# Token biases from three small matmuls, and attends of two layers with hi beside lo, in a four-layer cross attention

## The chip, the cores and the metric

One Trainium2 chip, all eight NeuronCores, one program on each: core b computes batch element b, and no core talks to another. The time is in device microseconds of the slowest core. Each core has TensorE (PE, matmuls out of SBUF into PSUM), VectorE (DVE), ScalarE (ACT), GpSimd (POOL) and SyncE (SP, which here only issues loads). Engines run their own instruction lists and wait for each other on semaphores.

## The reference

A state x of (8, 112, 256) goes through four cross attentions over one context of (8, 375, 512). Layers 0, 1 and 3 have 16 heads of 64; layer 2 has an RMS norm in front, 16 query heads of 16 and 4 key/value heads. For layers 0, 1 and 3:

```python
q = hidden_states @ Wq                       # 112 x 1024
k = encoder_hidden_states @ Wk               # 375 x 1024
v = encoder_hidden_states @ Wv
logits = jnp.einsum('bhqd,bhkd->bhqk', q, k) * HEAD_DIM ** (-0.5)
col_bias = jnp.zeros((HW, T), logits.dtype)
col_bias = col_bias.at[:, token_indices_A].set((-SUPPRESS * (1.0 - mask_A))[:, None])
col_bias = col_bias.at[:, token_indices_B].set((-SUPPRESS * (1.0 - mask_B))[:, None])
probs = jax.nn.softmax(logits + col_bias, axis=-1)
out = jnp.einsum('bhqk,bhkd->bhqd', probs, v)  # then heads side by side
out = out @ Wo + bo + residual
```

So in four of the 375 columns of the logits, those of two tokens A and two tokens B, a bias of -20 (1 - mask) of the row is set; B overwrites A, and a negative index counts from the end.

## The kernel before, in words

Keys and values of all layers depend on the context alone, so they are computed along the way as fill for PE. Each of the three big layers is cut into four quarters (units u = 0 to 11) of four heads: a unit is two keys pieces (128 columns of Wk against the context, 376 wide) and three values pieces (125 rows of the context against 256 columns of Wv). Precision comes from splitting: every operand of the large products is written as hi + lo, each of type fp32r, and three products are summed, hi hi, hi lo and lo hi (`PASSES`, `three` at L350). ACT rounds the hi part out of PSUM or out of the raw weights, DVE subtracts to get the lo part (`low`, L669), and for weights POOL does the subtraction (L845).

Heads go in pairs n = 0 to 31 (eight per layer). The steps of a pair are: *scores* (six matmuls of 376 columns, L468, or four in layer 2, L461); DVE adds the bias, stores and takes the row's extreme in one pass for each head (L728); ACT exponentiates and sums (L592); DVE takes the reciprocal (L734) and scales head 0 (L738), and head 1 is scaled by DVE too, or by POOL (L866) in the layers where `POOL_NORM` is 1; *transpose* (six PE transposes, L483, into one PSUM bank per head); ACT and DVE split the transposed probabilities into pT_hi and pT_lo; *attend* (L486), which in the big layers is `three` over 3 chunks of tokens: nine matmuls whose weights are 128 columns of v_hi or v_lo (two heads of 64) and whose moving operand is pT of both heads, 224 columns; only the blocks in which the head of v and the head of pT agree are used, and ACT copies one of them to oT, DVE the other (L752). *output* multiplies oT with Wo (L525) and adds up in one bank over the layer. After a layer DVE adds the residual (L760), and the *turn* transposes x for the next layer's queries (L419); into layer 2 the RMS norm lies between.

The order is written out by hand. `order()` makes one list `ORDER` of steps, which every engine walks: for each layer, pair by pair, scores n, transpose n - 1, attend n - 1 or n - 2 (`LAGS`), output, and after every such step as many fill pieces as a digit of `FILL` says; `QUERY_SLOTS` says after which scores the later quarters of the queries come, and `OUT_LATE` the order of attend and output at a layer's end. The scores have one bank per head, the attend has a single bank (`ps_pv`), and the pieces a ring of two.

The token biases are made on DVE in 7 steps per layer (`token_bias`, L674) of up to 375 elements on 112 rows, by comparing a row of column numbers with the indices, which are loaded 112 times over: three steps for layer 0 at once, four among the first pieces, and those of the other two layers one by one after the attends 0 to 13. SP issues the load of x and the first query weights, then masks and tokens (L323, L324), then the four parts of the context with the first key weights (L326), then the rest.

Of the kernel before, what the change touches and what calls it, by code (L numbers as in the profile page):

```python
# [21 lines left out]
F32 = mybir.dt.float32  # L22
# [13 lines left out]
BIAS_STEPS = 7  # L36
EARLY_STEPS = 3
# [39 lines left out]
def writes_by(layer):  # L77
# [21 lines left out]
def pool_heads(n):  # L99

    return sum(POOL_NORM[i // PAIRS] for i in range(n))

# [53 lines left out]
NUMBER = {piece: m for m, piece in enumerate(PIECES)}  # L156

# [26 lines left out]
def program(nc, io, out):  # L184
    with ExitStack() as ctx:
# [3 lines left out]
        def split(name, shape):  # L189
# [15 lines left out]
        v = split("v", [TK, RING, TCH, QW])  # L205
# [3 lines left out]
        pT = split("pT", [TK, 2, TCH, 2, S])  # L209
# [7 lines left out]
        masks = sb("masks", [S, 2])  # L217
# [7 lines left out]
        neg_bias = [sb("neg_bias0", [S, T])[:]] + [ctx_raw[0:S, i, 0:T] for i in range(2)]  # L225
        col = sb("col", [S, T])
        chosen = [sb(f"chosen{i}", [S, T]) for i in range(2)]

        no_bias = chosen[0]
        tok_i = sb("tok_i", [S, 12], I32)  # L230
        tok = sb("tok", [S, 12])
        wrap = sb("wrap", [S, 12])
        gain = sb("gain", [S, 2])
# [13 lines left out]
        ps_s, ps_t, ps_p, ps_pv, ps_o = bank[0:2], bank[2:4], bank[4:6], bank[6], bank[7]  # L247

        names = """dma_masks dma_rows dma_ctx0 dma_ctx1 dma_ctx2 dma_ctx3 dma_x_wq dma_wk0 dma_wk1 dma_wv0 dma_wv1 dma_wq0 dma_wq1 dma_wo0 dma_wo1
            dma_wk2 dma_wq2 dma_wo2 dma_out  # L250
            pe_p pe_s pe_t pe_pv pe_wo
            act_ctx act_wk act_wv act_wk2 act_p act_exp act_t act_o act_root
            dve_ctx dve_p dve_wv dve_max dve_inv dve_norm dve_t dve_o dve_acc dve_step dve_table dve_ms dve_xn
# [14 lines left out]
        def output_rows(n, e):  # L268

            if n // PAIRS != 2:  # L270
                return slice(e * HD, (e + 1) * HD)
            g = 2 * (n % 2) + e
            return slice(g * GROUP_ROWS, (g + 1) * GROUP_ROWS)

# [20 lines left out]
        def _(sp):  # L295
# [27 lines left out]
            sp.dma_start(masks[:], io["masks"]).then_inc(sems["dma_masks"], 16)  # L323
            sp.dma_start(tok_i[:], io["tokens"]).then_inc(sems["dma_masks"], 16)  # L324
# [24 lines left out]
        def _(pe):  # L349
# [122 lines left out]
            def transpose(n):  # L472
                for e in range(2):

                    if e == 1 and POOL_NORM[n // PAIRS]:
                        pe.wait_ge(sems["pool_norm"], pool_heads(n + 1))
                    else:
                        pe.wait_ge(sems["dve_norm"], 2 * n - pool_heads(n) + e + 1)

                    if n:  # L480
                        pe.wait_ge(sems["dve_t"], 2 * (n - 1) + e + 1)
                    for t in range(TCH):
# [476 lines left out]
```

## Time and profile before

| | |
|---|---|
| median of 3 runs | 229.67 us (229.58 to 230.16) |
| the profiled execution's own time | 229.34 us |
| its spans, cores 0 to 7 | 225.1, 227.1, 225.6, 226.7, 226.7, 226.5, 226.2, 225.2 us |
| granted clock of TensorE | 0.998 to 1.000 |
| busy: PE, DVE, ACT, POOL (core 3) | 96%, 69%, 57%, 37% |
| moved by DMA | 22 MB, mean 98 GB/s |

The page is of core 3; the answers below are of core 1, the slowest. An engine's busy share is an average over stages, and matmuls are pipelined, so two ways of reading are used for PE: the stretches, which give busy time between two points, and the chain of waits, whose pieces have the true distance from one group of instructions to the next. A group "x9" of 1.01 us means nine matmuls at 0.112 us each, though a single one is shown with a mean of 285 ns.

### The profile page before, as it was taken

To read this page: it belongs to the slowest core of one execution; us is meant where nothing else is said; L and a number is where in the kernel's file an instruction comes from. 1 tells how busy PE (TensorE), PEld (TensorE's weight loads), DVE (VectorE), ACT (ScalarE), POOL (GpSimd) and SP (SyncE) were. 2 spreads that over 40 slices of the span, in tenths; PEclk is the share of its full clock that TensorE was granted. 3 is DMA by queue.
4 is the path that set the end of the run, shared out by engine and by line. 5 is a ranking of instruction groups with operands and counts; after the bars stand their busy time and mean duration, and the time that the engine had idled before them with its cause. 6 is when DMAs were issued, how large, how long until landed. Compare 5 with 4: busy or idle time off the path is not lost.

```text
span 226.7 us, 4428 instructions; the slowest of 8 cores (225.1 to 227.1 us)
## 1 busy us (share of the span) xinstructions
PE 218.4 (96%) x1538; PEld 194.2 (86%) x1538; DVE 157.0 (69%) x460; ACT 128.3 (57%) x336; POOL 83.6 (37%) x117
## 2 busy tenths in 40 slices
PE   5899999999999999999999999999999899999994
PEld 5568999899899998899988898888888799888792
DVE  0637588974799435758668865598898259778981
ACT  2344577763766324479557456379676327546660
POOL 1016556844356131149957250027772600000000
PEclk9999999999999999999999999999999999999999
DMA  5999999963201971002523303000000000000000
GB/s 101 253 319 318 265 252 308 325 231 97 93 18 74 253 228 77 4 0 95 186 93 95 93 0 93 4 0 3 0 0 1 3 0 4 0 0 3 0 0 20
DMA packets 8292, 22.16 MB, mean 98 GB/s; under 512 B 880, under 2 KB 3808, under 8 KB 7888
## 3 DMA queue, kind: packets, MB, share of 16 engines
q1 hardware_dynamic: 8272, 21.90, 32.1%
q8 instruction: 12, 0.20, 0.3%
q14 instruction: 8, 0.07, 0.1%
HBM read 21.78 MB, written 0.11 MB: 97 GB/s over the span
## 4 chain that ended last, share of the span: by engine, by line
PE 88%; DVE 4%; DMA 2%; issue 2%; ACT 2%; POOL 1%; SPq 1%; DVEq 0%; ACTq 0%
PE bank L357 52%; PE bank L483 10%; PE bank L468 7%; PE bank L525 5%; PE bank L407 4%; PE bank L365 4%; DMA first<-in_ctxT_wk 2%; PE bank L500 2%; PE bank L461 1%; DVE pT_lo L669 1%; PE bank L432 1%; PE bank L379 1%; POOL probs L866 1%; ACT pT_hi L549 1%; ACT probs L592 1%
## 5 line engine op out<-in xcount | busy, mean ns | idle before, releaser
L845 POOL TENSOR_TENSOR wv_lo<-wv_raw,wv_hi 128x256 fp32r<-128x256 f32 (+1 forms) x46 | 34.3, 776 | 32.0 <-ACT wv_hi L549 32.0
L357 PE MATMUL bank<-wv_hi,ctxT_hi 128*125 128x256 f32 (+1 forms) x140 | 42.0, 300 | 0.1
L845 POOL TENSOR_TENSOR wk_lo<-wk_raw,wk_hi 128x256 fp32r<-128x256 f32 (+1 forms) x45 | 33.6, 777 | 22.2 <-ACT wk_hi L549 22.1
L357 PE MATMUL bank<-wv_lo,ctxT_hi 128*125 128x256 f32 (+1 forms) x140 | 39.6, 283 | 0.0
L357 PE MATMUL bank<-wv_hi,ctxT_lo 128*125 128x256 f32 (+1 forms) x140 | 39.6, 283 | 0.0
L592 ACT ACTIVATE probs<-probs,neg_max 112x375 f32<-112x375 f32 x64 | 38.2, 605 | 0.0
L549 ACT ACTIVATE pT_hi<-bank 125x336 fp32r<-125x336 f32 x64 | 25.5, 446 | 16.3 <-PE bank L483 16.3
L357 PE MATMUL bank<-ctxT_hi,wk_hi 128*128 128x376 f32 x92 | 32.7, 355 | 0.0
L669 DVE TENSOR_TENSOR pT_lo<-bank,pT_hi 125x336 fp32r<-125x336 f32 x64 | 29.6, 501 | 3.7 <-ACT pT_hi L549 3.5
L357 PE MATMUL bank<-ctxT_lo,wk_hi 128*128 128x376 f32 x92 | 30.8, 335 | 0.0
L357 PE MATMUL bank<-ctxT_hi,wk_lo 128*128 128x376 f32 x92 | 30.7, 333 | 0.0
L483 PEld LDWEIGHTS bank<-ident,probs 112*125 112x125 f32 x192 | 24.2, 188 | 7.4 <-issue 5.1
L483 PE MATMUL bank<-ident,probs 112*125 112x112 f32 x192 | 29.2, 285 | 0.9 <-POOL probs L866 0.8
L866 POOL TENSOR_TENSOR probs<-probs,row_inv 112x375 f32<-112x375 f32 x16 | 13.0, 811 | 42.0 <-DVE row_inv L734 42.0
L357 PEld LDWEIGHTS bank<-wv_hi,ctxT_hi 128*125 128x125 f32 x140 | 26.0, 186 | 2.2 <-issue 1.8
L669 DVE TENSOR_TENSOR kT_lo<-bank,kT_hi 128x376 fp32r<-128x376 f32 x24 | 13.0, 547 | 20.1 <-ACT kT_hi L549 19.9
L738 DVE TENSOR_SCALAR probs<-probs,row_inv 112x375 f32<-112x375 f32 x48 | 25.7, 535 | 1.7
L357 PEld LDWEIGHTS bank<-wv_lo,ctxT_hi 128*125 128x125 f32 x140 | 26.1, 186 | 0.1
L549 ACT ACTIVATE v_hi<-bank 125x256 fp32r<-125x256 f32 x36 | 13.7, 381 | 21.8 <-PE bank L357 20.3
L357 PEld LDWEIGHTS bank<-wv_hi,ctxT_lo 128*125 128x125 f32 x140 | 26.0, 186 | 0.0
L549 ACT ACTIVATE kT_hi<-bank 128x376 fp32r<-128x376 f32 x24 | 11.6, 483 | 24.9 <-PE bank L357 24.8
L669 DVE TENSOR_TENSOR v_lo<-bank,v_hi 125x256 fp32r<-125x256 f32 x36 | 15.1, 422 | 14.1 <-ACT v_hi L549 11.8
(97 smaller groups left out, 448.2 us busy)
## 6 DMA issues: line engine op xcount, KB each, us to landing
wv_raw<-in_wv SPq DMA_DIRECT2D x11, 512.0 KB, 4.5
wk_raw<-in_wk SPq DMA_DIRECT2D x11, 512.0 KB, 6.2
wo<-in_wo SPq DMA_DIRECT2D x3, 1024.0 KB, 13.6
x_wq<-in_wq SPq DMA_DIRECT2D x2, 1024.0 KB, 10.2
first<-in_ctxT_wk SPq DMA_DIRECT2D x4, 316.0 KB, 6.9
x_wq<-in_wq SPq DMA_DIRECT2D x1, 768.0 KB, 12.2
wv_raw<-in_wv_wide SPq DMA_DIRECT2D x1, 640.0 KB, 5.6
rows_in<-in_rows SPq DMA_DIRECT2D x1, 560.0 KB, 18.0
```

What stands on the lines that cost most here:

```text
L357: last = nc.tensor.matmul(dst, lhs(a, c), rhs(b, c), start=(i == 0), stop=(i == total - 1))
L365: last = nc.tensor.matmul(piece_bank(NUMBER[("keys", 0, p)])[:, 0:TP], wk_first[:, c, p * P:(p + 1) * P], ctx_raw[:, c, :], start=(c == 0) ...
L407: last = nc.tensor.matmul(dst[:, p * S:(p + 1) * S], wq[:, i % 2, c, first:first + P], x[:, c, :], start=(c == 0), stop=(c == CC - 1))
L468: last = nc.tensor.matmul(ps_s[e][0:S, 0:TP], qT[a][half(e), u % QUARTERS, p, :], kT[b][half(e), u % RING, p, :], start=(a == b), stop=(a ...
L483: last = nc.tensor.transpose(ps_t[e][0:TK, t * S:(t + 1) * S], probs[:, n % HELD, e, t * TK:(t + 1) * TK], ident[0:S, 0:S])
L525: nc.tensor.matmul(ps_o[0:S, 0:C], oT[:, w % 2, :], weights, start=first, stop=(i == PAIRS - 1)).then_inc(sems["pe_wo"], 1)
L549: return nc.scalar.activation(dst, src, ACT.Copy, scale=scale)
L592: nc.scalar.activation(probs[:, n % HELD, e, :], probs[:, n % HELD, e, :], ACT.Exp, bias=neg_max[:, n % HELD, e:e + 1], scale=-1.0, accum_ ...
L669: return nc.vector.tensor_tensor(dst, src, hi.bitcast(F32), ALU.subtract)
L738: nc.vector.tensor_scalar(probs[:, n % HELD, e, :], probs[:, n % HELD, e, :], row_inv[:, n % HELD, e:e + 1], None, ALU.mult).then_inc(sems ...
L845: return nc.gpsimd.tensor_tensor(dst, raw, hi.bitcast(F32), ALU.subtract)
L866: nc.gpsimd.tensor_tensor(probs[:, n % HELD, 1, :], probs[:, n % HELD, 1, :], row_inv[:, n % HELD, 1:2].to_broadcast([S, T]), ALU.mult).th ...
```

## The change

- **Attend of layers 0 and 1** (`ATTEND` "dve"). v is kept with each head's 64 hi columns beside its 64 lo columns, and pT with hi beside lo for each head, so one matmul of 128 weight columns and 224 moving columns gives all four products of one head and one chunk. An attend is 2 heads x 3 chunks = 6 matmuls. The product lo lo is left unused. DVE sums the two halves of the upper 64 rows (`tensor_reduce` into `summed`) and adds the lower 64 rows' first half, head by head, into oT; ACT has no part in it. Layers 2 and 3 stay as they are but for the layout of pT.
- **Token biases.** Two tensors of 96 rows are loaded from ACT's queue: for each layer and each of hi and lo, four rows with a token index, those that overwrite it, and the mask. DVE makes a one-hot row of each (nothing where it is overwritten) and the factor 20 (mask - 1) split in hi and lo; three matmuls of 32 rows and 376 columns, put after the first query piece and the warm-up on PE, give the three biases, which ACT copies to SBUF. The 21 steps of `token_bias` go; POOL clears `no_bias`.
- **Who scales.** `NORM` says it by head: in layer 0 ACT scales head 0, DVE head 1; in layers 1 and 2 DVE head 0, POOL head 1; in layer 3 DVE both.
- **Order.** `FILL`, `QUERY_SLOTS` and `OUT_LATE` have new digits.

```diff
-    {"queries2": "00", "scores": "11112010", "transpose": "00000000", "attend": "00000100", "output": "0001", "turn": "1"},
+    {"queries2": "10", "scores": "01112000", "transpose": "00001010", "attend": "00001000", "output": "0001", "turn": "1"},
...
-QUERY_SLOTS = ((-1, -1, 1), (-1, 0, 0), (-1,), (-1, 0, 0))
+QUERY_SLOTS = ((-1, -1, 0), (-1, 0, 1), (0,), (-1, 0, 2))
-OUT_LATE = (0, 1, 1, 1)
-POOL_NORM = (0, 1, 1, 0)
+OUT_LATE = (1, 1, 1, 1)
+NORM = (("act","dve"),("dve","pool"),("dve","pool"),("dve","dve"))
+ATTEND = ("dve","dve","plain","plain")
...
-            sp.dma_start(masks[:], io["masks"]).then_inc(sems["dma_masks"], 16)
-            sp.dma_start(tok_i[:], io["tokens"]).then_inc(sems["dma_masks"], 16)
...
+            def token_bias():
+                pe.wait_ge(sems["dve_bias"], 1)
+                for i in range(3):
+                    rows = slice(32 * i, 32 * (i + 1))
+                    last = nc.tensor.matmul(BIAS_BANKS[i][0:S, 0:TP], gain_parts[rows], one_hot[rows], start=True, stop=True)
+                last.then_inc(sems["pe_bias"], 1)
...
+                        for e in range(2):
+                            for t in range(TCH):
+                                last = nc.tensor.matmul(ps_pv[:, products(e)], v[:, u % RING, t, (2 * p + e) * P:(2 * p + e + 1) * P],
+                                                        pT[:, n % 2, t, e].rearrange("p part s -> p (part s)"), start=(t == 0), stop=(t == TCH - 1))
...
+            act.dma_start(tok_i[:], io["tokens"]).then_inc(sems["dma_masks"], 16)
+            act.dma_start(masks[:], io["masks"]).then_inc(sems["dma_masks"], 16)
...
+                nc.vector.tensor_reduce(summed[:, n % 2], ps_pv[0:HD, 0:4 * S].rearrange("p (e part s) -> p e s part", e=2, part=2),
+                                        op=ALU.add, axis=AX.X).then_inc(sems["dve_sum"], 1)
+                dve.wait_ge(sems["dve_sum"], attended_by(n + 1, "dve"))
+                for e in range(2):
+                    last = nc.vector.tensor_tensor(oT[half(e), w % 2, :], ps_pv[HD:P, products(e, 1)], summed[:, n % 2, e], ALU.add)
+                last.then_inc(sems["dve_o"], 1)
...
+                own = tok[:, 0:1]
+                step_done(nc.vector.tensor_scalar(wrap[:, 1:4], tok[:, 1:4], own, None, ALU.is_equal))
+                step_done(nc.vector.tensor_reduce(wrap[:, 0:1], wrap[:, 1:4], op=ALU.max, axis=AX.X))
+                step_done(nc.vector.scalar_tensor_tensor(own, wrap[:, 0:1], float(2 * T), own, ALU.mult, ALU.add))
+                nc.vector.tensor_scalar(one_hot, col, own, None, ALU.is_equal).then_inc(sems["dve_step"], 1)
...
-                    if step[1] < 2 * BIAS_STEPS:
-                        token_bias(1 + step[1] // BIAS_STEPS, step[1] % BIAS_STEPS)
```

What stands in the engines' rows at three places. First the attend of pair 0. On PE, before, between the last queries of layer 0 and the scores of pair 2:

```order
L407 MATMUL bank<-x_wq 128x112 x4
L357 MATMUL bank<-pT_hi,v_hi 128x224
L357 MATMUL bank<-pT_lo,v_hi 128x224
L357 MATMUL bank<-pT_hi,v_lo 128x224
L357 MATMUL bank<-pT_hi,v_hi 128x224
L357 MATMUL bank<-pT_lo,v_hi 128x224
L357 MATMUL bank<-pT_hi,v_lo 128x224
L357 MATMUL bank<-pT_hi,v_hi 128x224
L357 MATMUL bank<-pT_lo,v_hi 128x224
L357 MATMUL bank<-pT_hi,v_lo 128x224
L468 MATMUL bank<-kT_hi,qT_hi 112x376 x2
L468 MATMUL bank<-kT_lo,qT_hi 112x376 x2
```

and now, with the end of a values piece ahead and the next piece behind:

```order
L378 MATMUL bank<-wv_hi,ctxT_hi 125x256
L378 MATMUL bank<-wv_lo,ctxT_hi 125x256
L378 MATMUL bank<-wv_hi,ctxT_lo 125x256
L540 MATMUL bank<-pT,v 128x224 x6
L378 MATMUL bank<-wv_hi,ctxT_hi 125x256
L378 MATMUL bank<-wv_lo,ctxT_hi 125x256
L378 MATMUL bank<-wv_hi,ctxT_lo 125x256
```

Nine matmuls have become six. On DVE the same place, before (the lo part of the pair's probabilities, the scaling of pair 1, a values and a queries piece, the copy to oT, and a bias step):

```order
L669 TENSOR_TENSOR pT_lo<-bank,pT_hi 125x3x112 x2
L734 RECIPROCAL row_inv<-row_sum 112x1
L738 TENSOR_SCALAR probs<-probs,row_inv 112x375
L734 RECIPROCAL row_inv<-row_sum 112x1
L738 TENSOR_SCALAR probs<-probs,row_inv 112x375
L669 TENSOR_TENSOR v_lo<-bank,v_hi 125x256
L672 SCALAR_TENSOR_TENSOR qT_lo<-bank,qT_hi 128x224
L752 COPY oT<-bank 64x112
L679 TENSOR_SCALAR chosen<-col,tok 112x375
```

and now:

```order
L725 TENSOR_TENSOR pT<-bank,pT 125x3x112 x2
L774 RECIPROCAL row_inv<-row_sum 112x1 x2
L778 TENSOR_SCALAR probs<-probs,row_inv 112x375
L725 TENSOR_TENSOR v<-bank,v 125x4x64
L797 TENSOR_REDUCE summed<-bank 64x224
L801 TENSOR_TENSOR oT<-bank,summed 64x112 x2
L725 TENSOR_TENSOR v<-bank,v 125x4x64
```

The copy and the bias step are gone, the reduction and two adds have come, and one of the two scalings is ACT's.

Second, PE at the start of the program, before (warm-up, first queries, warm-up, first keys of context and weights unsplit, first values):

```order
L348 UNCONDITIONAL_BRANCH
L393 MATMUL bank<-ident 128x128 x5
L407 MATMUL bank<-x_wq 128x112 x4
L393 MATMUL bank<-ident 128x128
L365 MATMUL bank<-first 128x376 x8
L379 MATMUL bank<-wv_raw,first 125x256 x4
```

and now:

```order
L369 UNCONDITIONAL_BRANCH
L414 MATMUL bank<-ident 128x128 x5
L436 MATMUL bank<-x_wq 128x112 x4
L414 MATMUL bank<-ident 128x128
L421 MATMUL bank<-pT 112x376 x3
L386 MATMUL bank<-first 128x376 x8
L436 MATMUL bank<-x_wq 128x112 x4
L400 MATMUL bank<-wv_raw,first 125x256 x4
L436 MATMUL bank<-x_wq 128x112 x4
```

The three bias matmuls stand ahead of the first keys, and two more query pieces (L436) stand before and behind the first values.

Third, DVE near the end of layer 2, from the bias pass of pair 22's scores to the copy of pair 20, before:

```order
L728 ISA probs,neg_max<-bank,chosen 112x375
L728 ISA neg_max 112x1
L728 ISA probs,neg_max<-bank,chosen 112x375
L728 ISA neg_max 112x1
L669 TENSOR_TENSOR v_lo<-bank,v_hi 125x256
L734 RECIPROCAL row_inv<-row_sum 112x1
L738 TENSOR_SCALAR probs<-probs,row_inv 112x375
L734 RECIPROCAL row_inv<-row_sum 112x1
L669 TENSOR_TENSOR pT_lo<-bank,pT_hi 125x3x112 x2
L752 COPY oT<-bank 32x112
```

and now, up to the pass of pair 23:

```order
L768 ISA probs,neg_max<-bank,no_bias 112x375
L768 ISA neg_max 112x1
L768 ISA probs,neg_max<-bank,no_bias 112x375
L768 ISA neg_max 112x1
L725 TENSOR_TENSOR pT<-bank,pT 125x3x112 x2
L774 RECIPROCAL row_inv<-row_sum 112x1
L778 TENSOR_SCALAR probs<-probs,row_inv 112x375
L774 RECIPROCAL row_inv<-row_sum 112x1
L794 COPY oT<-bank 32x112
L725 TENSOR_TENSOR kT_lo<-bank,kT_hi 128x376
L768 ISA probs,neg_max<-bank,no_bias 112x375
```

The values piece that lay between the scores and the scaling is gone from there, and a keys piece has come behind the copy.

## Rows read from the trace of the kernel before

**Rows 1.** The list of cores: span and granted clock.

```profile
core 0: 225.1 us, clock 0.999
...
core 1: 227.1 us, clock 0.998
```

**Rows 2.** The page: each engine's busy us, share and instructions.

```profile
PE 218.4 (96%) x1538; PEld 194.2 (86%) x1538; DVE 157.0 (69%) x460; ACT 128.3 (57%) x336; POOL 83.6 (37%) x117
```

**Rows 3.** Layers 0 and 1, core 1: stretch, length, then each engine's busy us.

```profile
24.00:80.50 56.50, 56.47 (x419) 52.46 (x417) 43.04 (x117) 34.69 (x86) 30.54 (x41) 1.00 0.58 189
...
94.00:137.50 43.50, 43.48 (x320) 39.99 (x321) 31.57 (x90) 26.89 (x71) 26.52 (x36) 1.00 0.22 76
```

**Rows 4.** The chain of waits of core 1: start, us, what.

```profile
31.41 1.44 PE bank L357 x12
...
33.73 1.01 PE bank L357 x9
...
83.89 2.07 PE bank L357 x12
...
152.97 0.68 PE bank L500 x6
```

**Rows 5.** Groups of instructions on DVE, core 1: shapes, count, busy us, mean ns.

```profile
L669 DVE TENSOR_TENSOR kT_lo<-bank,kT_hi 128x376 fp32r<-128x376 f32 x24 | 13.1, 547 | 20.6 <-ACT kT_hi L549 20.4
...
L669 DVE TENSOR_TENSOR v_lo<-bank,v_hi 125x256 fp32r<-125x256 f32 x36 | 15.1, 421 | 14.1 <-ACT v_hi L549 11.9 <-ACT v L549 2.0
...
L752 DVE COPY oT<-bank 64x112 f32<-64x112 f32 x24 | 6.7, 278 | 3.0 <-PE bank L357 2.3
...
L738 DVE TENSOR_SCALAR probs<-probs,row_inv 112x375 f32<-112x375 f32 x48 | 26.3, 548 | 1.7
...
L689 DVE TENSOR_SCALAR chosen<-chosen,gain 112x375 f32<-112x375 f32 x3 | 2.0, 655 | 0.1
```

**Rows 6.** Groups of instructions on ACT, core 1.

```profile
L549 ACT ACTIVATE oT<-bank 64x112 f32<-64x112 f32 x24 | 6.1, 255 | 11.2 <-PE bank L357 11.1
```

**Rows 7.** The chain at the end of layer 1.

```profile
137.05 0.43 PE bank L525 x2
...
137.51 0.67 PE bank L525 x2
...
140.38 0.38 PE bank L419 x2
```

**Rows 8.** The chain in layer 2.

```profile
152.33 0.65 PE bank L483 x6
...
153.65 0.53 PE bank L461 x4
...
166.53 1.63 PE bank L357 x12
...
178.18 0.66 PE bank L525 x2
```

**Rows 9.** The first microseconds in order of time, core 1: start, us, engine, line.

```profile
1.44 0.56 SPq L323 DMA_DIRECT2D masks<-in_masks  x1
...
2.50 1.84 SPq L326 DMA_DIRECT2D first<-in_ctxT_wk  x4
...
5.44 0.17 DVE L792 TENSOR_SCALAR gain<-masks 112x2 f32<-112x2 f32 x1 [3.53 <-DMA tok_i<-in_tokens]
...
8.33 8.39 PE L365 MATMUL bank<-first 128*128 128x376 f32 x16 [0.81 <-DMA first<-in_ctxT_wk]
```

**Rows 10.** Stretches in the start: PE, PEld, DVE, ACT, POOL, clock, DMA share, GB/s.

```profile
3.50:4.00 0.50, 0.50 (x3) 0.23 (x2) 0.00 (x0) 0.00 (x0) 0.00 (x0) 1.00 1.00 308
...
5.50:6.00 0.50, 0.50 (x4) 0.50 (x4) 0.43 (x3) 0.00 (x0) 0.00 (x0) 1.00 0.80 81
```

**Rows 11.** Weight loads of the first keys in order of time, core 1.

```profile
14.13 0.34 PEld L365 LDWEIGHTS bank<-first 128*128 128x128 f32 x1 [0.29 <-issue]
...
14.66 1.45 PEld L365 LDWEIGHTS bank<-first 128*128 128x128 f32 x5 [0.19 <-issue]
```

More of the change, by code:

```diff
@@ L35 @@
 SUPPRESS = 20.0
[L36 to L37 removed]
+BIAS_ROWS = 96
+NOWHERE = T
 KV_HEADS, HD2 = 4, 16
@@ L223, in program @@
         table = sb("table", [S, 3])
[L225 to L233, printed above, removed]
+        neg_bias = [sb(f"neg_bias{i}", [S, T]) for i in range(3)]
+        no_bias = sb("no_bias", [S, T])
+        tok_i = sb("tok_i", [BIAS_ROWS, 4], I32)
+        tok = sb("tok", [BIAS_ROWS, 4])
+        wrap = sb("wrap", [BIAS_ROWS, 4])
+        early = pT[0:BIAS_ROWS].rearrange("p i t e part s -> p (i t e part s)")
+        one_hot, gain_parts, gain_hi = early[:, 0:TP], early[:, TP:TP + S], early[:, TP + S:TP + 2 * S]
+        gain, col = probs[0:BIAS_ROWS, 2, 0, 0:S], probs[0:BIAS_ROWS, 1].rearrange("s e t -> s (e t)")[:, 0:TP]
         ident = sb("ident", [P, P])
@@ L273, in output_rows, with products, by_head, value_heads @@
             return slice(g * GROUP_ROWS, (g + 1) * GROUP_ROWS)
+        def products(e, parts=2):
+            return slice(e * 2 * S, (e * 2 + parts) * S)
+        def by_head(src):
+            return src.rearrange("p (h d) -> p h d", d=HD)
+        def value_heads(u, t, part):
+            if ATTEND[BIG[u // QUARTERS] if u < 2 * QUARTERS else 3] == "plain":
+                return by_head(v[:, u % RING, t, part * QW:(part + 1) * QW])
+            return v[:, u % RING, t].rearrange("p (h part d) -> p h part d", part=2, d=HD)[:, :, part]
         def half(e):
@@ L576, in piece @@
                     u, t = which
-                    last = copy(v[HI][:, u % RING, t, :], src[0:TK, 0:QW])
+                    last = copy(value_heads(u, t, HI), by_head(src[0:TK, 0:QW]))
                     if u == V2_UNIT:
@@ L621, in _ @@
                 elif kind == "attend":
-                    attended(step[1])
+                    if ATTEND[step[1] // PAIRS] == "plain":
+                        attended(step[1])
                     if step[1] == 2 * PAIRS - 1:
@@ L707, in piece @@
                     u, t = which
-                    last = low(v[LO][:, u % RING, t, :], src[0:TK, 0:QW], v[HI][:, u % RING, t, :])
+                    last = low(value_heads(u, t, LO), by_head(src[0:TK, 0:QW]), value_heads(u, t, HI))
                     if u == V2_UNIT:
@@ L898, in _ @@
                     scored = None
-                if step[0] == "scores" and POOL_NORM[step[1] // PAIRS]:
+                if step[0] == "scores" and "pool" in NORM[step[1] // PAIRS]:
                     scored = step[1]
@@ L914, in twice, with bias_rows @@
     return np.concatenate([w, w], axis=-1)
+def bias_rows(indices, mask_a, mask_b):
+    tokens = np.full((BIAS_ROWS, 4), NOWHERE, np.int32)
+    masks = np.ones((BIAS_ROWS, S), np.float32)
+    for i, ((a0, a1), (b0, b1)) in enumerate(indices):
+        rows = ((a0, b0, b1), (a1, b0, b1, a0), (b0,), (b1, b0))
+        for part in (HI, LO):
+            for k, row in enumerate(rows):
+                tokens[32 * i + 16 * part + k, 0:len(row)] = row
+                masks[32 * i + 16 * part + k] = mask_a if k < 2 else mask_b
+    return {"tokens": tokens, "masks": masks}
 def kernel(**inputs):
```

128 lines of the change are left out of this document (69 added, 59 removed), and 6 rows, old and new, of the table FILL.

## The prediction

> **What bounds the kernel now.** First the list of cores: the spans run from 225.1 to 227.1 us [rows 1], and the slowest core sets the time, so I read core 1. The profiled execution took 229.34 us, 2.2 more than core 1's span, and the median of the runs shown is 229.67. The page says who works: TensorE (PE) is busy 96% of the span [rows 2], and the chain that ended last runs over PE nearly all the way. The table of stretches then shows that this is so in every layer: layer 0 (24 to 80.5 us) and most of layer 1 (94 to 137.5) are PE from end to end, with VectorE (DVE) at 43.04 of 56.5 and 31.57 of 43.5; layers 2 and 3 have idle PE, which the chain shows below. DVE's busy time is the second thing to read in these rows [rows 3]. So what leaves PE in layers 0 and 1 is worth its full price as long as DVE, with 13.5 and 11.9 us free there, does not take over.
>
> **The attends.** Step by step from the chain of waits: an attend of layers 0, 1 and 3 is nine matmuls of 224 columns and takes 1.01 us on PE; layer 2's attend is six matmuls of the same 224 columns and takes 0.68 [rows 4]. The new attend of layers 0 and 1 is again six of 224 columns, with the halves of v side by side in the 128 weight columns. Nothing but the count differs, so I price it at 0.68: 16 pairs x 0.33 = **5.3 us off PE**. From one side the saving could be 0 (if putting hi beside lo cost what it saves; layer 2's rows speak against it), from the other 16 x 3 x 0.12 = 5.8, at the pitch of the 256-column matmul (1.44 / 12) [rows 4].
>
> **What DVE gets.** Per pair one copy of 64x112 (0.278 us) goes, and a sum over the hi and lo of the probabilities (64 partitions, 448 elements read) and two adds of 64x112 come. No such sum is in the trace. The nearest rows: 256 and 376 elements out of PSUM take 0.421 and 0.547, about 1.05 ns an element, so 448 make 0.62 [rows 5]. Bounds: 0.42 (no more than the 256-element pass) and 1.25 (twice the slope, for a read with a stride). I take 0.62, and 0.27 for each add, with 0.05 for the wait between: 1.2 in place of 0.28, **+0.9 us per pair**, 14.4 in all. Against it stand the token biases that leave DVE, 14 steps inside layers 0 and 1 at about 0.6 (0.655 in the row; about 8 us) [rows 5], and in layer 0 the scaling of head 0, 8 x 0.55 [rows 5], which ACT takes over. DVE then has 43.0 - 4.6 - 4.4 + 7.2 = 41.2 us of 53.8 in layer 0, and 31.6 - 4.0 + 7.2 = 34.8 of 40.8 in layer 1: 77 and 85%. It stays under PE on average, but not everywhere. ACT gives up 16 copies at 0.255 [rows 6] and gets 8 scalings, put at DVE's 0.55: nothing, since ACT is free 21.8 of 56.5 us there [rows 3].
>
> **Where the longer path shows.** One PSUM bank holds the products, so the next attend and the output wait for DVE's last add, 0.9 us later than now. With fill between (0.43 + 1.44 or more) it is covered; at the end of layer 1 it is not. There the last attend ends at 137.05, one output covers 0.43, the last one starts at 137.51, and DVE's chain to the turn at 140.38 follows [rows 7]. All of it shifts: **+0.9**. In layer 0 the attend follows its transposes after one values piece (1.44) in three steps, while ACT and DVE need about 1.6 for two passes each, a little under DVE's 376-element one of 0.547, the second of DVE's behind the first of ACT's: +0.15 each. In layer 1 pair 13 has no fill, as before, but DVE has 0.9 more and PE 0.33 less in it; and the transposes of pair 15 have 1.1 us less above them (one keys piece, 2.07, for two values pieces, 2.88, and a shorter attend). Together **+0.8** (bounds 0 and 2.5).
>
> **Layers 2 and 3: the order of fill.** The change moves pieces forward: layer 3 loses two (2.07 + 1.44), layer 2 gains one, layer 0 gains one, layer 1 trades a values for a keys piece. PE's sum stays. Only idle time counts. From 166.53 to the output that starts at 178.18 and ends at 178.84 PE has 2 x 1.63 + 3 x 0.65 + 4 x 0.68 + 0.53 + 3 x 0.43 = 9.75 us of work in 12.3 [rows 7, 8]: 2.5 idle, the latency of the last pairs of layer 2. Between the scores of pair 22 and the last output, now two keys pieces (4.1) stand where two values pieces (2.9) stood, and ACT's exponentials of pair 22 no longer queue behind v9.1. **-1.2** (bounds -2.5 and 0). In layer 3 pair 24 has less under it and only two fewer pieces feed PE: **+0.6** (bounds 0 and 2.5).
>
> **The start.** The two small loads leave the sync queue, so the first context part is issued at 1.44, in the place of the masks, instead of 2.50 [rows 9]. Before, the rate fell from 308 to 81 GB/s while the DMA engines stayed 0.80 to 1.00 busy [rows 10]: small packets. The new loads have 96 rows each, and run beside x_wq instead of ahead of the context. PE gets three matmuls that wait for DVE: DVE's chain after the masks land (5.4 before, 4.5 to 5.4 now) is six small steps of 0.21 (0.17 in the row and a gap of 0.04), 0.42 for one_hot (as the 256-element pass of rows 5), and 0.75 for three 112-element steps: ready at 6.9 to 7.8. PE is through with its warm-up by 7.5 (8.33 less the idle 0.81). The three take 3 x 0.17 at the pitch of the high rate (2.07 / 12) and about 1.0 at the low one. So the keys start at about 8.5 instead of 8.33, a loss of 0.2; but there is PE's clock: the weight loads of L365 come every 0.63 us (0.34 and 0.29 idle) up to 14.13, then every 0.29 (1.45 for five) [rows 11], the levels of 1.2 and 2.4 GHz, though the column of the granted clock prints 1.00 throughout. PE had stood idle for 0.81 us just before 8.33 [rows 9]. Cores 0 and 1 differ by 2.0 us at the end [rows 1], and that difference is made here: from the first scores on they keep step. If PE works through, the slowest core may rise sooner, by up to 3 us, worth 1.5. Also two query pieces now lie before the values that wait for wk's landing. Sum for the slowest core **-0.8** (bounds -2.5 and +0.8).
>
> On the start a rule of the Trainium skill is weighed. The row shows one queue issuing all, with 1.06 us of issue between the masks and the context. The Trainium skill, "DMA: Bandwidth & Descriptors", section "Issuing engines are not separate DMA queues", says that loads of different engines end on the same 16 DMA engines and interleave, so that spreading them saves only the issuer's time. By the rule alone the context gains nothing once the engines are full, and the 43 KB of masks come off its share: the start would give 0 to +0.2 rather than -0.8, and the time 0.8 to 1.0 more than forecast. By the row the engines are full of small packets there, and these no longer stand ahead.
>
> **Sum.** -5.3 + 0.9 + 0.8 - 1.2 + 0.6 - 0.8 = -5.0; 229.34 - 5.0 = 224.3, and with part of the 0.33 by which the median of the runs lies above, 224.5.
>
> **Rivals.** (a) More comes: the clock of the slowest core rises early (-2.5 instead of -0.8) and layer 2 loses 2.5 of idle time. 224.5 - 1.7 - 1.3 = 221.5. For it: the spread of rows 1; against: eight cores each have to be lucky. (b) DVE takes part of it back: the reduction costs 1.25 and the layer-1 steps without fill expose it, 8 x 0.25 there, 1.0 more at T-to-attend places, and 0.5 at the turn: about +3, 227.4. For it: 85% in layer 1, in program order; against: 11.9 us free now. (c) Slower: the same mechanism past its point. Free DVE time per pair is 6.0 / 8 = 0.75 in layer 1 and 12.6 / 8 = 1.6 in layer 0. Only if the attend on DVE costs x more than I say, with 8(x - 0.75) + 8(x - 1.6) above 5.2, so x over 1.5, is the change slower; at 1.7 it is 8.4 back, 232.9. That asks for 5 ns an element against 1.05 in rows 5. (d) The merged attend takes 1.01 as before, since hi and lo side by side feed PE slower: 224.5 + 5.3 = 229.8, no change. Layer 2's 0.68 speaks against.
>
> **Chances.** Forecast 0.58 (its own range 222.6 to 226.0), (a) 0.16, (b) 0.18, (c) 0.04, (d) 0.04. A change of 0.3% (0.7 us) is what a measurement can tell. Faster: 0.58 + 0.16 + 0.18 = 0.92; within: 0.04; slower: 0.04. The range takes (a) and (b) nearly whole: 221.2 to 227.8.
>
> **What would show it.** Six matmuls of the new attend in 0.68 us; the reduction at 0.62 and the adds at 0.27 on DVE; layer 0's stretch shorter by 2.6 less small waits; the turn into layer 2 starting 3.3 to 3.5 us after the last attend of layer 1 plus 0.9; DVE's busy share near 85% in layer 1 and no PE wait on oT or probs over 0.5 us there; first scores of the slowest core before 23.4. Wrong it is if PE waits for DVE in layers 0 and 1 sum above 3 us, if the bias matmuls hold the keys beyond 9 us, or if an attend takes over 0.8.

## The result and the profile after

The changed kernel takes 227.69 us (median of 10 runs, 226.75 to 229.39) against 229.99 for the kernel before beside it (229.32 to 231.01): ratio 0.990, 95% interval 0.988 to 0.992. It is faster by 2.3 us; the forecast was 5, and 224.5 lies below every run. The profiled execution took 227.49 us. In some executions, of either kernel, two or more cores run at a much lower granted clock (mostly near 0.87) and take 17 us longer or more; the times and ratios here leave such executions out and the means over cores such cores, and the last two runs below, where nearly every execution was so, have only a mean over cores.

Not all of the 2.3 us lies in the cores' work. The time exceeds the span of the slowest core by 2.2 to 2.5 us in the kernel before (medians on three chips) and by 1.8 us in the changed kernel and all the variants of it that follow. So the slowest core's span gives about 1.6 to 1.9 of the 2.3, and 0.4 to 0.7 comes from outside the spans. The prediction had no term for that, and what causes it stays open.

The page, and the list of cores (span, granted clock), which answers to [rows 1, 2]:

```profile
span 225.7 us, 4287 instructions; the slowest of 8 cores (220.9 to 225.7 us)
PE 213.1 (94%) x1493; PEld 189.6 (84%) x1493; DVE 151.6 (67%) x468; ACT 129.7 (57%) x331; POOL 83.0 (37%) x118
core 1: 225.3 us, clock 0.992
...
core 3: 220.9 us, clock 1.000
core 4: 223.0 us, clock 0.998
core 5: 225.7 us, clock 0.992
```

PE is busy 5.3 us less (218.4 before), yet the span of the slowest core falls by 1.4. It is luck that this is the forecast sum of the attends to the tenth: the two pages are of different cores, and the one after contains work at a lower clock, as shown below. And the cores, which lay within 2.0 us, now lie within 4.8: core 3 fell from 226.7 to 220.9, core 1 only from 227.1 to 225.3 and core 5 from 226.5 to 225.7. So something happens on some cores.

The same span cut at the same four places (first scores, and the transposes with which the next layer starts), first of the kernel before, core 1; columns as in [rows 3]:

```profile
23.36:80.49 57.13, 57.10 (x424) 52.89 (x423) 43.18 (x118) 35.33 (x87) 30.54 (x41) 1.00 0.59 190
80.49:140.38 59.89, 59.70 (x434) 54.82 (x433) 41.13 (x119) 35.59 (x92) 28.20 (x39) 1.00 0.25 88
140.38:180.90 40.52, 38.81 (x277) 33.78 (x277) 29.83 (x94) 26.30 (x74) 18.54 (x25) 1.00 0.01 2
180.90:227.10 46.20, 42.88 (x326) 37.58 (x324) 32.66 (x104) 22.57 (x70) 0.00 (x0) 0.99 0.01 4
```

and of the changed kernel, core 5, with three short stretches of layer 0 behind them:

```profile
23.65:83.47 59.82, 57.59 (x412) 53.11 (x411) 39.73 (x118) 37.93 (x88) 31.35 (x43) 0.97 0.59 183
83.47:142.57 59.10, 57.58 (x412) 52.62 (x409) 42.14 (x128) 35.37 (x85) 29.48 (x41) 1.00 0.26 90
142.57:183.21 40.64, 39.77 (x289) 35.19 (x289) 30.16 (x95) 25.60 (x74) 16.32 (x22) 1.00 0.01 1
183.21:225.70 42.49, 39.57 (x302) 34.31 (x300) 31.32 (x102) 21.80 (x68) 0.00 (x0) 1.00 0.01 4
52.00:54.00 2.00, 1.87 (x12) 1.88 (x13) 1.62 (x6) 0.98 (x4) 0.44 (x1) 0.78 0.25 60
54.00:56.00 2.00, 2.00 (x9) 1.60 (x8) 0.64 (x4) 0.38 (x1) 0.00 (x0) 0.50 0.52 205
56.00:58.00 2.00, 2.00 (x14) 1.47 (x14) 1.19 (x4) 0.25 (x1) 0.00 (x0) 0.87 0.00 0
```

Layers 1 to 3 did as forecast or better. Layer 1: 59.9 to 59.1 (forecast: -2.64 + 0.9 + 0.35 + 0.63 for the traded piece = 59.1). Layer 2: 40.5 to 40.6 with one piece (1.44) more in it (forecast +0.24). Layer 3: -3.7, of which 3.5 is work moved out. Layer 0 is the failure: 57.1 should have become 56.4 (-2.64 + 0.45 + 1.44) and became 59.8. The start gave +0.3 (first scores at 23.65 after 23.36) instead of -0.8.

What happened in layer 0 is in three rows of core 5: two of ACT and one of PE in order of time, the idle time just before and its releaser in brackets:

```profile
44.47 0.47 ACT L587 ACTIVATE kT_hi<-bank 128x376 fp32r<-128x376 f32 x1
48.52 1.06 ACT L587 ACTIVATE wk_hi<-wk_raw 128x1024 fp32r<-128x1024 f32 x1 [3.58 <-DMA wk_raw<-in_wk]
52.13 0.93 PE L540 MATMUL bank<-pT,v 125*128 125x224 f32 x6 [2.23 <-DVE pT L725]
```

and in its chain:

```profile
34.11 14.39 DMA wk_raw<-in_wk
...
49.49 0.37 ACT v L587
...
50.23 0.54 DVE probs L768
50.77 0.46 DVE probs L768
51.24 0.84 DVE pT L725 x2
52.13 0.93 PE bank L540 x6
53.05 2.44 PE bank L378 x12
```

Read from the last row upwards: a values piece of 12 matmuls takes 2.44 us instead of 1.44 [rows 4], at a granted clock of 0.50 in the stretch above, the lower of the two levels (1.2 GHz for 2.4). Before the attend ahead of it PE stood idle for 2.23 us, waiting for DVE's halves of the probabilities. DVE waited for ACT, and ACT, which works in program order, stood 3.58 us at the splitting of the key weights of unit 4, with the copies of values and probabilities queued behind it. The weights were on their way for 14.4 us. In the kernel before, core 1, the same ACT instruction started without a wait:

```profile
46.06 1.06 ACT L549 ACTIVATE wk_hi<-wk_raw 128x1024 fp32r<-128x1024 f32 x1
```

Its load was issued at 34.27 and was 11.8 us on its way, so it landed in the moment in which ACT came to it. On the eight cores this load took 10.8 to 12.3 us before, and 12.7 to 14.7 us after the change.

It is issued at about the same time, but SyncE's queue shows what stands ahead of it. Before:

```profile
26.84 0.55 SPq L309 DMA_DIRECT2D wv_raw<-in_wv  x1
...
29.79 0.65 SPq L318 DMA_DIRECT2D wo<-in_wo  x1
34.27 0.33 SPq L300 DMA_DIRECT2D wk_raw<-in_wk  x1
```

and now:

```profile
28.02 0.55 SPq L332 DMA_DIRECT2D wv_raw<-in_wv  x1
...
30.80 0.81 SPq L341 DMA_DIRECT2D wo<-in_wo  x1
34.11 0.33 SPq L323 DMA_DIRECT2D wk_raw<-in_wk  x1
```

Ahead of the key weights of unit 4 stand six loads, two of them 1 MB each for layer 1, which starts at 83 us. The first of the six waits for a buffer and is now issued 1.2 us later, so more of them should still be on their way when the key weights are asked for (argued, not shown). ACT comes to its instruction at 44.94, 1.1 us sooner, and the load lands 2.4 us later (48.50 for 46.07). Together, a load that was just in time is 3.6 us late.

The wait varies over the cores. ACT waits 1.7 us on core 3, 2.2 to 3.1 on five cores, and 3.7 and 3.6 on cores 1 and 5. PE's wait follows from it: 2.3 and 2.2 us on cores 1 and 5 (and there the granted clock falls, on core 1 already to 0.90 in the stretch in which the wait ends), 1.0 to 1.8 on cores 0, 2, 4 and 6, less on cores 3 and 7. Cores 1 and 5 pay twice, the wait and about 1.7 us at the low clock (1.00 on the 12 matmuls alone), and the slowest core is the time of the kernel.

### The profile page after: what moved, and what is told of

Its sections match the earlier page's. It is cut to its first block, busy times and chain, and to the rows that moved or that the text cites. A ratio compares the mean times of both kernels' runs of the same rounds, so it can differ in the third digit from the quotient of the medians.

```text
span 225.7 us, 4287 instructions; the slowest of 8 cores (220.9 to 225.7 us)
## 1 busy us (share of the span) xinstructions
PE 213.1 (94%) x1493; PEld 189.6 (84%) x1493; DVE 151.6 (67%) x468; ACT 129.7 (57%) x331; POOL 83.0 (37%) x118
## 4 chain that ended last, share of the span: by engine, by line
PE 78%; DMA 12%; DVE 3%; issue 2%; SPq 2%; POOL 1%; ACT 1%
PE bank L378 43%; PE bank L512 10%; DMA wk_raw<-in_wk 6%; PE bank L497 6%; DMA x_wq<-in_wq 5%; PE bank L562 5%; PE bank L436 4%; PE bank L540 4%; PE bank L529 3%; PE bank L490 2%; POOL wk_lo L895 1%; SPq L347 1%; DVE probs L768 1%; PE bank L400 1%; ACT v L587 1%
## 5 line engine op out<-in xcount | busy, mean ns | idle before, releaser
L895 POOL TENSOR_TENSOR wv_lo<-wv_raw,wv_hi 128x256 fp32r<-128x256 f32 (+1 forms) x46 | 33.8, 764 | 26.6 <-ACT wv_hi L587 26.6
L895 POOL TENSOR_TENSOR wk_lo<-wk_raw,wk_hi 128x256 fp32r<-128x256 f32 (+1 forms) x45 | 33.0, 763 | 27.2 <-ACT wk_hi L587 27.2
L378 PE MATMUL bank<-wv_hi,ctxT_hi 128*125 128x256 f32 (+1 forms) x140 | 42.5, 304 | 0.1
L378 PE MATMUL bank<-wv_hi,ctxT_lo 128*125 128x256 f32 (+1 forms) x140 | 40.2, 287 | 0.0
L587 ACT ACTIVATE pT<-bank 125x336 fp32r<-125x336 f32 x64 | 25.4, 449 | 19.2 <-PE bank L512 18.9
L725 DVE TENSOR_TENSOR v<-bank,v 125x256 fp32r<-125x256 f32 (+1 forms) x39 | 15.7, 408 | 23.2 <-ACT v L587 22.8
L725 DVE TENSOR_TENSOR pT<-bank,pT 125x336 fp32r<-125x336 f32 x64 | 29.4, 501 | 1.7 <-ACT pT L587 1.6
L512 PE MATMUL bank<-ident,probs 112*125 112x112 f32 x192 | 28.6, 284 | 0.0
L587 ACT ACTIVATE v<-bank 125x256 fp32r<-125x256 f32 (+1 forms) x39 | 14.1, 369 | 23.8 <-PE bank L378 22.4
L768 DVE CUSTOM_DVE_ANT_0 probs<-bank,neg_bias 112x375 f32<-112x375 f32 x48 | 24.3, 543 | 2.4 <-PE bank L497 2.1
```

What stands on the lines that cost most here:

```text
L378: last = nc.tensor.matmul(dst, lhs(a, c), rhs(b, c), start=(i == 0), stop=(i == total - 1))
L512: last = nc.tensor.transpose(ps_t[e][0:TK, t * S:(t + 1) * S], probs[:, n % HELD, e, t * TK:(t + 1) * TK], ident[0:S, 0:S])
L587: return nc.scalar.activation(dst, src, ACT.Copy, scale=scale)
L725: return nc.vector.tensor_tensor(dst, src, hi.bitcast(F32), ALU.subtract)
L768: nc.vector.tensor_tensor_reduce(out=probs[:, n % HELD, e, :], in0=ps_s[e][0:S, 0:T], in1=bias, scale=1.0, scalar=3.0e38, op0=ALU.add, op1 ...
L895: return nc.gpsimd.tensor_tensor(dst, raw, hi.bitcast(F32), ALU.subtract)
```

## The experiments

Theory L: layer 0 lost the gain to the late key weights of unit 4, with the fall of the clock behind that wait. Rival V: the longer path over DVE took it back (rival (b) of the prediction). Rival G: holding back the loads would help any kernel. For the start, theory Q and its rivals are named at the runs. All are edits of the changed kernel where nothing else is said. The runs were taken on several chips; the kernel before ran beside each of them and took 229.24 to 230.08 us.

**The layer-1 loads later.**

```diff
-            layer_weights(1)
             for u in range(4, 2 * QUARTERS):
                 unit_weights(u)
+                if u == 5:
+                    layer_weights(1)
```

> The changed kernel, with the two 1 MB loads of layer 1 (wq and wo) issued after unit 5's loads instead of before unit 4's. Theory L (ScalarE waits in layer 0 for the raw key weights of unit 4, which land behind these 2 MB; VectorE, then PE wait, and PE falls to the low rate on the cores that wait longest): no DMA wait of wk_hi in layer 0, PE's 0.3 to 2.3 us before the attend of pair 3 or 4 gone, granted clock back to 0.998 or more on every core, time 3 us below the changed kernel, 224.5 to 225. Rival V (PE waits because VectorE's new attend path is long): the wait of PE stays, time as the changed kernel, 227.5.

Measured: 223.96 us (223.76 to 225.48), ratio 0.976 (0.973 to 0.978); 3.7 less than the changed kernel, and better than the 224.5 to 225 expected. In the profiled execution all spans lie between 221.1 and 222.0, the clock is 0.998 to 1.0, and ACT has no wait for wk_raw left. The mean over cores falls only from 223.2 to 221.6; the median of the slowest core from 225.9 to 222.2. Rival V falls: DVE's work is the same. The layers of its slowest core, core 7 (layers 0 and 1 in one row):

```profile
23.93:138.88 114.95, 113.41 (x820) 104.50 (x819) 82.52 (x246) 73.12 (x173) 60.68 (x84) 1.00 0.46 140
138.88:179.50 40.62, 39.74 (x289) 35.19 (x289) 30.17 (x95) 25.60 (x74) 16.33 (x22) 1.00 0.00 1
179.50:222.00 42.50, 39.59 (x303) 34.29 (x301) 31.31 (x102) 21.79 (x68) 0.00 (x0) 1.00 0.01 4
```

From the first scores to the end that is 198.07 us against 203.74 before: -5.7, where the prediction's terms behind the start add up to -4.2.

**The same loads later in the kernel before.** The same edit in the unchanged kernel.

> The kernel before, with the two 1 MB loads for layer 1 issued only behind the loads of unit 5. Theory L (in the changed kernel PE reaches the key weights of unit 4 before the DMA does): before the change these weights came just in time (ACT waited 0 to 0.5 us for wk_hi), so the later loads change nothing: 229.6 to 230.2. Rival G (holding back the two loads is a general gain, nothing to do with the change): the kernel before gains the same 3.7 us as the changed one, about 226.3.

Measured: 229.38 us against 229.24 beside it, ratio 1.000 (0.998 to 1.002). The place of the loads is worth nothing where they were in time, and 3.7 us where they are late. Rival G falls.

**Only plain attends.**

```diff
-ATTEND = ("dve","dve","plain","plain")
+ATTEND = ("plain","plain","plain","plain")
```

> The changed kernel with the attends of all layers as before: nine matmuls, two copies. Step of the prediction (an attend costs PE 0.33 us less, 16 times): PE does 5.3 us more work in layers 0 and 1. Theory L: in layer 0 most of its half, 2.6, vanishes in the wait for the load, and the clock does not fall, so the time is 1 to 2.5 us above the changed kernel, 228.7 to 230. If the attend's saving was real in full in both layers: 232. If it was not real: 227.5.

Measured: 229.81 us, ratio 1.001 (0.999 to 1.003): 2.1 more than the changed kernel by the times, 2.5 by the two ratios. With nine matmuls per attend PE and ACT come later to the key weights (ACT waits 0.6 us for wk_raw on core 5, up to 1.5 on the others, and PE's waits for the probabilities are at most 0.5), which hides most of the fault. So the attends are worth 2.1 to 2.5 where the load spoils them. Where it doesn't, the next run tells. The load itself is still slower than before: 13.1 us on its way on core 5, for 11.9 in the kernel before and 14.4 in the changed one. So part of its lateness comes with the new order or the new start, not with the attends.

**Plain attends, loads later.**

> The run with later layer-1 loads, with the attends of layers 0 and 1 as before (nine matmuls). With no load to wait for, the attend's saving should be there in full: 5.3 us of PE less the 0.9 at the turn, so 4.4 above the run with later loads alone, 228.4. If the attend was worth only what the changed kernel showed against its plain form (2.5): 226.5.

Measured: 229.12 us (ratio 0.997, 0.995 to 0.999), 5.2 more than with the new attends by the times, 4.8 by the ratios (expected 4.4), and 4.7 in the mean over cores. Its layers 0 and 1 on core 5:

```profile
24.17:82.72 58.55, 58.55 (x436) 54.55 (x435) 34.35 (x102) 39.74 (x96) 30.73 (x43) 1.00 0.57 181
82.72:143.76 61.04, 60.20 (x435) 55.26 (x433) 35.72 (x112) 36.59 (x93) 28.46 (x40) 1.00 0.30 92
```

119.6 us against 114.95: 4.6 of the 5.2 lie there. 16 x 0.33 = 5.3 less 0.9 at the end of layer 1 would be 4.4. It also shows what the rest of the change is worth without the new attends and with the loads later: 0.3%, for the token biases, the scaling and the new order, and about half of it lies outside the spans.

**The reduction twice.** The loads later, and a second reduction of the same products into a tile that nobody reads: 16 x 0.61 us more on DVE.

> The run with later layer-1 loads, with the reduction of each of the 16 attends done twice on VectorE (the second into a tile nobody reads), +0.6 us for each pair on the way to the next attend. Theory L (VectorE is not the bound in layers 0 and 1): +0.6 at the end of layer 1 and at most 0.5 beside, 224.6 to 225.1. Theory V (VectorE is the bound or nearly so): 16 x 0.6 = 9.6 in large part, over 228.

Measured: 225.70 us, ratio 0.984 (0.980 to 0.988): 1.7 more than with one. DVE's groups in layers 0 and 1 (busy us, mean ns), and the chain at the end of layer 1, core 2:

```profile
L799 DVE TENSOR_REDUCE summed<-bank 64x224 f32<-64x448 f32 x16 | 9.7, 606 | 0.0
L801 DVE TENSOR_REDUCE extra<-bank 64x224 f32<-64x448 f32 x16 | 9.7, 606 | 0.0
...
134.87 0.62 DVE summed L799
...
136.66 0.70 PE bank L564 x2
```

From the sum to the last output is 1.79 us there and 1.27 with one reduction, so 0.5 to 0.6 is the end of layer 1, as theory L has it. The other 1.2 is more than it expected (0 to 0.5) and far from the 9.6 of rival V. It lies in layers 0 and 1 too: on core 2 they take 116.55 us instead of 114.95, and of these 1.6 us PE's idle time explains 0.8 (2.3 for 1.5, the end of layer 1 included). The rest stands as busy PE, and its cause stays open. So DVE isn't the bound, but its slack is not free either: nearly a fifth of what is added to it shows.

**The old order of fill.** The loads later, with the four rows of the fill, the query slots and the lateness of the outputs as they were before.

> The run with later layer-1 loads, with the fill digits, query slots and output order of before the change; the attends and biases stay new. By the prediction's term for the order (-1.2 in layer 2, +0.6 in layer 3): 0.6 above the run with later loads, 224.6. If the old order starves PE in layer 3 or 2 less: same, 224.0. If the new digits also carry what VectorE's longer attends need: 226 or more.

Measured: 227.02 us, ratio 0.988 (0.985 to 0.991): 3.1 more than with the new order (2.2 in the mean over cores), against an expected 0.6. Core 1, cut as above:

```profile
24.37:139.05 114.68, 112.20 (x808) 102.48 (x807) 81.11 (x246) 70.58 (x171) 57.80 (x79) 1.00 0.42 138
139.05:179.47 40.42, 38.81 (x277) 33.77 (x277) 29.70 (x94) 26.29 (x74) 18.50 (x25) 1.00 0.00 1
179.47:225.30 45.83, 42.92 (x327) 37.58 (x324) 32.66 (x104) 22.57 (x70) 0.02 (x1) 1.00 0.01 4
```

Layers 0 and 1 take as long as in the new order, though the new order holds 2.07 us more work there (a values piece more in layer 0, a keys for a values piece in layer 1): PE stands idle 2.5 us instead of 1.5 and is less densely filled. Layers 2 and 3 take 3.1 more, of which 2.1 is that work. So 1.8 us are lost in layers 0 and 1, where the old fill does not cover the new attend's path, 1.1 in the last two layers, and 0.4 before the first scores, which vary by that much from core to core. PE's waits show part of the first (us in total, times, longest):

```profile
PE bank L563 <- DVE oT L802: 1.6, 3, 0.9
...
PE bank L541 <- issue: 0.5, 1, 0.5
```

With the new order L563 waits once for L802, 0.9, at the end of layer 1, and L541 does not wait. The prediction had taken the fill of layers 0 and 1 as it stood and asked what it did not cover; what the reordering covered there it did not count as part of the change.

**Masks and tokens behind the first context part.** Back to SyncE's queue, with the bias matmuls behind the first keys.

```diff
             for c in range(CTC):
                 ...
+                if c == 0:
+                    sp.dma_start(tok_i[:], io["tokens"]).then_inc(sems["dma_masks"], 16)
+                    sp.dma_start(masks[:], io["masks"]).then_inc(sems["dma_masks"], 16)
```

> The changed kernel, with tokens and masks issued by SyncE behind the first context part instead of from ScalarE's queue at once, and the three bias matmuls and their copies behind the first keys. Theory M (448-byte and 16-byte rows beside x_wq delay it from 4.0 to 5.1 us to 5.7 to 7.1): x_wq lands at 4 to 5 again, first keys start at 7 to 8, first scores at 21 to 22.5 instead of 22.3 to 23.9. With theory L the time gains nothing from it, since the key weights of unit 4 land at 47 to 48.5 us whatever the start: 227.5. Rival (x_wq is late because the context is issued 1 us sooner and shares the engines): x_wq stays at 6 to 7.

Measured: 228.63 us, ratio 0.995 (0.993 to 0.997), 0.9 more than the changed kernel where none was expected. x_wq lands at 4.2 to 5.0 us and the keys start at 6.0 to 7.4, as theory M has it. But the first scores come at 22.7 to 26.9 us, not at 21 to 22.5: PE comes to the second query piece before wq is there, waits 1.0 to 3.0 us, and the granted clock of seven cores, as a mean over the span, falls to 0.983 to 0.992.

**Both: loads later and masks behind.**

> Both edits together: the later layer-1 loads and the masks behind the context. L and M together: 223.3 to 224.0, and 1 us under the run with later loads alone; first scores at 21 to 22.5 us, no wait in layer 0. If the start is bounded by the landing of the key weights of unit 1 instead, no better than the later loads alone.

Measured: 226.14 us, ratio 0.984 (0.982 to 0.986); 223.3 to 224 was expected. Missed, for the same reason. Core 5, its PE row (releaser in brackets) and the stretch behind it:

```profile
17.50 1.72 PE L440 MATMUL bank<-x_wq 128*128 128x112 f32 x8 [4.23 <-DMA x_wq<-in_wq]
```

```profile
18.00:20.00 2.00, 2.00 (x9) 1.81 (x9) 0.35 (x1) 0.74 (x3) 0.00 (x0) 0.50 0.96 356
```

A faster start ran into a load that is issued behind the whole context and the first values weights: first scores at 23.1 to 26.2 us. This gave theory Q: the query pieces that the change put ahead of the values wait for the rest of wq, and belong behind them.

**The query pieces behind the values.** The run before, with one more edit.

```diff
-    {"queries": "2120", "scores": "20000000", ...
+    {"queries": "4100", "scores": "20000000", ...
```

> As the run with both edits (later layer-1 loads, masks behind the context), and the first digits of the fill list of layer 0 as before the change (4100 in place of 2120): the first two values pieces come ahead of the second quarter of the queries. Theory Q (the 224 of the start is lost since the second query piece follows the first keys at once and waits until its weights land at 16 to 17.5 us, after which PE is at the low rate): the wait of PE for x_wq, 1.8 to 4.2 us, gone, PE at the high rate from 16 us on, first scores at 21 to 22.5 us instead of 23.1 to 26.2, time 222.3 to 223. Rival (the masks' new place is itself what costs): 226 as with both edits.

Measured: 223.01 us (222.22 to 223.28), ratio 0.970 (0.967 to 0.973): faster than both kernels, by 7.1 and 4.7 us, and 3.1 less than without this edit. First scores at 21.9 to 23.4 us, spans 220.0 to 221.5, clock 0.998 to 1.0, no wait for wq left. Theory Q holds.

**The fill row alone.** The loads later and 4100, masks on ACT's queue.

> The changed kernel with the layer-1 loads later, and in layer 0's row of the fill all five query pieces but the first four moved behind the values (4100 for 2120); masks and tokens stay on ScalarE's queue. If the gain of the best run so far (223.0 against 224.0) came from the fill row alone: 223.0. If it came from the masks' place together with it (x_wq landing at 4.5 to 5.4 rather than 5.2 to 7.0): 223.7 to 224.2, first scores of the slowest core at 23.5 to 24.

Measured: the mean over cores is 220.87 us, against 226.27 for the kernel before on that chip (-5.4); with the masks behind as well it was 220.33 against 226.75 (-6.4), with the loads alone 221.63 against 226.64 (-5.0). So the two edits at the start are worth 0.4 us (the fill row) and 1.0 us (the masks) in the mean over cores, each from a different chip; neither was settled by a time of its own.

**The kernel before with masks and tokens on ACT's queue.**

> The kernel before, with the masks and the tokens issued by ScalarE instead of SyncE, at the same moment as the context's first loads. Theory A (small rows of a second queue delay the loads that stand beside them): x_wq lands at 5.7 to 7.1 us in place of 4.0 to 5.1, the first query matmul starts that much later, and the first scores of the slowest core come 0 to 1 us later: 229.8 to 231. Rival (the context gains from the free place in SyncE's queue, as the prediction had it): keys start earlier on every core and the time is 229 or less.

Measured: mean over cores 225.8 against 226.3, so no loss. x_wq lands at 5.2 to 7.6 us instead of 4.0 to 5.1, and in the chain the keys of core 1 start at 9.71 instead of 8.33. The chain of core 1:

```profile
7.21 2.05 PE bank L405 x8
9.26 0.45 PE bank L391 x2
9.71 6.86 PE bank L363 x16
16.57 1.73 PE bank L377 x8
```

The 16 key matmuls, 8.39 us before [rows 9], take 6.86, and the values start at 16.57 instead of 16.72. The start of the keys is not what sets the first scores here: what PE begins later it makes up by 16.6, and the first scores come at 21.5 to 23.2 us, against 21.5 to 23.4. Theory A's late x_wq is shown, the cost that it expected is not. What holds x_wq up was not told apart: in this order both the small rows and the second to fourth part of the context are issued closer behind it, and where the small loads stand between the first and the second part (the three runs above with the masks behind) it lands at 4.2 to 5.4 again. Full DMA engines are not the whole reason: on core 1 here they are busy only 0.36 and 0.27 of the time from 3.5 to 4.5 us, with x_wq still on its way, and 0.20 and 0.29 on core 5 of the changed kernel, against 1.00 and 0.84 on core 1 of the kernel before.

## Why the prediction was wrong

The direction was right, the size was not: -5.0 was forecast, -2.3 measured. On the slowest cores' spans the terms add up: -5.0 forecast, +3.4 for the late load, +1.1 for the start, -0.9 for layers 2 and 3 gives -1.4, from 227.1 to 225.7; what is left of the 2.3 lies outside that span and in the choice of execution. So errors of both signs are in the sum. Point by point.

- **Attends, -5.3: right.** Six matmuls of the new attend take 0.68 us in the chain of the profile after ("137.20 0.68"). With the loads in time the attends are worth 4.8 to 5.2 us of the time, the waits behind them already taken off, and 4.6 in the stretches of layers 0 and 1.
- **DVE's share, +0.9 per pair: right.** The reduction and the adds on core 5 (rows of the groups, mean ns second):

```profile
L797 DVE TENSOR_REDUCE summed<-bank 64x224 f32<-64x448 f32 x16 | 9.7, 606 | 0.0
L801 DVE TENSOR_TENSOR oT<-bank,summed 64x112 f32<-64x112 f32 x32 | 8.9, 277 | 0.8
```

  The forecast was 0.62 (from the slope of [rows 5]) and 0.27. The upper bound of 1.25 was twice the time and not, as the prediction says, twice the slope, which gives 1.09. Rivals (b) and (c) hung on a costlier reduction and fell with it: that 227.69 is close to the 227.4 of (b) is chance, as what took the gain back was a load. (d) fell with the 0.68. DVE's busy share in layer 1 is 71% of the whole layer and 76% from 96.98 to 139.70 us, not near the 85% forecast. One reason is that its eight scalings there took 0.49 us each where they had taken 0.69.
- **The end of layer 1, +0.9: right for the output, short for the whole.** "PE bank L562 <- DVE oT L801: 0.9" stands in PE's waits. But from the last attend's end to the turn it is 4.69 us (137.88 to 142.57) for 3.33 [rows 7], 1.4 more. About 0.4 of that is one instruction of DVE, the last one of the norm, which takes 0.90 us instead of 0.49. POOL splits weights at that time (139.83 to 143.01) and had nothing to do there before; that this is the reason is likely, but no run shows it.
- **"Together +0.8" for the small waits in layers 0 and 1: the step that failed.** It took PE, DVE and ACT into account and no load; the premise that what leaves PE is worth its full price "as long as DVE [...] does not take over" names DVE alone. Every instruction that ACT reaches sooner stands against DMA queues that did not get faster: in layer 0 they move 189 GB/s [rows 3]. The row that would have told is ACT's `wk_hi` at 46.06, with a load issued at 34.27 behind two of 1 MB: a path with no wait and no slack. It cost 3.4 us on the slowest core: 59.8 for 56.4. With the load in time the small waits themselves came to some 0.2 us rather than 0.8 (114.95 us for layers 0 and 1, against 117.02 - 5.28 + 0.9 + 2.07 = 114.71). The claim "ACT is free 21.8 of 56.5 us" was true and beside the point, since ACT works in order.
- **The order of fill, -1.2 + 0.6: layer 2 right, layer 3 wrong by 0.8.** Layer 2 gave +0.1 for +0.24, layer 3 -0.2 beside its moved work where +0.6 stood. And the order does most of its work elsewhere: taken away, it costs 3.1 us, more than half of it in layers 0 and 1.
- **The start, -0.8: failed,** by 1.1 on the slowest core (first scores at 23.65 after 23.36) and more on the others (before 21.5 to 23.4, after 22.3 to 23.9). It had the keys at 8.5 us. They began at 10.11, since x_wq, left where it had landed before (5.0), landed at 7.09. And "also two query pieces now lie before the values that wait for wk's landing" was given no price and misread: one of the two stands before the values and one behind, and it waits for wq. The profile after shows the price, 0.37 us on core 5 and up to 1.1 on others.

```profile
7.09 2.05 PE L436 MATMUL bank<-x_wq 128*128 128x112 f32 x8 [3.06 <-DMA x_wq<-in_xT_wq]
...
16.79 1.15 PE L436 MATMUL bank<-x_wq 128*128 128x112 f32 x8 [0.37 <-DMA x_wq<-in_wq]
```

In the stretches from 8 to 16 us the DMA engines are busy 0.94 to 0.99 of the time after the change and 0.90 to 1.01 before it: they were full and stayed so. The Trainium skill, "DMA: Bandwidth & Descriptors", section "Issuing engines are not separate DMA queues", says that spreading loads over issuers saves the issuer's time only. By that rule the start was to give 0 to +0.2, and +0.3 was measured, which is nearer than -0.8. The trace agrees in that the start gained nothing from the context's earlier issue. It does not show that the issuer's time was the only effect: x_wq landed 2 us later, with the engines less than a third busy from 3.5 to 4.5 us, and the +0.3 also holds the wait for wq.

## What to carry to other kernels

When an engine on the critical path gets faster, list for each load of that stage when it is issued, when it lands and when its first user reaches it, and take the gain off each slack; a load with none can become the new bound, as here, and an engine that works in order passes its wait on to everything behind it. Put loads that are needed late behind those needed soon. Treat a change's order of fill and its operations as one: the order that fitted the old durations is worth less with the new ones, here by 3 us on the slowest core.

## What was not expected of the hardware

- A 2.2 us wait of PE in the middle of a dense stretch was followed by a granted clock of 0.78, 0.50 and 0.87 in three stretches of 2 us. It cost about 1.7 us on top of the wait (0.44 + 1.00 + 0.26 in the three stretches); on cores 0, 2, 4 and 6 of the same execution waits of 1.0 to 1.8 us were followed by no fall. The length of the wait alone does not tell: at the start of the run with both edits, core 0 waited 3.0 us for wq and its clock stayed at 1.00.
- x_wq, issued at 0.74 us by SyncE before and after, landed at 4.0 to 5.1 us with the masks and tokens on the same queue behind it, and at 5.2 to 7.6 with these two small loads on ACT's queue and the four context parts directly behind x_wq. Which of the two does it is open.
- The change of the load order alone moved the mean core by 1.6 us and the slowest by 3.7: the time of eight cores is that of their spread.
